# Attention row maxima: the first eight units of each head read a second copy of its queries and keys on the other 64 partitions

## The edit

Each head from 2 on is loaded twice. The copy (all keys, and the first 512 queries, which is what units 0 to 7 need) goes into the place of head h+1, on the other side than head h, as soon as the head that ran there before has done its scores. Units 0 to 7 read the copy; units 8 to 31 and the scores read the head's own place, which is loaded when the copy that stood there has been read by its units, one head later than before. GpSimd also waits for the copies before it overwrites what they are loaded from.

```diff
--- before.py
+++ after.py
@@ -52,6 +52,8 @@
 MAX_UNITS = 2 * TILES
 LEAD = 4
 EARLY = 2 * LEAD
+COPY_Q = EARLY // 2 * P
+FIRST_COPY = SIDES
 NEG_CYCLE = TILES - LEAD
 NEG_LOADS = 1
 CTX_BUFS = 2
@@ -143,6 +145,11 @@
 def neg_loaded(h):
 
     return (h // STACKS + 1) * NEG_LOADS * DMA
+
+
+def copied(h):
+
+    return h // SIDES * LOADS * DMA
 
 
 def stacked(h):
@@ -276,6 +283,7 @@
         quad_ready = sem("quad_ready")
 
         stack_in = [sem(f"stack_in{i}") for i in range(STACKS)]
+        copy_in = [sem(f"copy_in{i}") for i in range(SIDES)]
         ones_set = sem("ones_set")
         neg_in = [sem(f"neg_in{i}") for i in range(STACKS)]
         scores_ready = sem("scores_ready")
@@ -386,6 +394,19 @@
                 for part in range(PARTS):
                     yield from load_part(h, part, slice(0, SEQ))
 
+            def load_copy(h):
+
+                slot, side, row = slot_of(h + 1), h // QUAD % 2, h % QUAD * HEAD_DIM
+                q = cuts[row:row + HEAD_DIM, side, :, 0:COPY_Q]
+                k = cuts[QUAD_ROWS + row:QUAD_ROWS + row + HEAD_DIM, side, :, :]
+                first = 0
+                for a, reps in BAND_GROUPS:
+                    rows = stack_rows(h + 1, first * HEAD_DIM, reps * HEAD_DIM)
+                    first += reps
+                    sp.dma_start(q_stack[rows, slot, 0:COPY_Q].bitcast(F32), q[:, a:a + 1, :].broadcast_to([HEAD_DIM, reps, COPY_Q]))\
+                        .then_inc(copy_in[h % SIDES], DMA)
+                    sp.dma_start(k_stack[rows, slot, :].bitcast(F32), k[:, 0:reps, :]).then_inc(copy_in[h % SIDES], DMA)
+
             def store_raw(n):
 
                 _, g, t = WORK[n]
@@ -447,7 +468,7 @@
                     pass
             for n in range(BLOCKS, A_GROUPS):
                 load_x(n)
-            others = (x for h in range(1, QUAD) for x in load_stacks(h))
+            others = (x for h in range(1, QUAD - 1) for x in load_stacks(h))
             for n, (kind, g, t) in enumerate(WORK):
                 if kind == "qk" and g > 0:
                     store_raw(n)
@@ -455,6 +476,7 @@
                         next(others, None)
                     if (g, t) == (1, BLOCKS - 1):
                         load_raw(1)
+            load_copy(FIRST_COPY)
             load_neg(0)
             sp.wait_ge(evacuated, len(WORK) - BLOCKS)
             for b in range(BATCH):
@@ -478,11 +500,14 @@
                 load_neg(h + 1)
                 if h % QUAD == 0 and 2 + h // QUAD < QUADS:
                     load_raw(2 + h // QUAD)
-                if h + STACKS < ALL_HEADS:
+                later = h + STACKS - 1
+                if later < ALL_HEADS:
 
                     sp.wait_ge(scores_ready, item(h, TILES - 1, BLOCKS - 1) + 1)
-                    sp.wait_ge(quad_ready, (h + STACKS) // QUAD)
-                    for _ in load_stacks(h + STACKS):
+                    after(sp, quad_ready, later // QUAD)
+                    load_copy(later)
+                    sp.wait_ge(ring_filled, RING_BASE[h + 1])
+                    for _ in load_stacks(later):
                         pass
                 block, odd = divmod((h + 1 - FLIP_HEAD) * len(FLIP_CYCLES), TPB)
                 if not odd and 1 <= block <= POOL_BLOCKS:
@@ -562,8 +587,12 @@
 
                 pe.wait_ge(ring_freed, k + 1)
                 buf, qt, lo = h % STACKS, unit // 2, unit % 2 * 2 * TOK
-                rows, slot = stack_rows(h, 0, ROWS), slot_of(h)
-                if unit == 0:
+                copy = h >= FIRST_COPY and unit < EARLY
+                place = h + 1 if copy else h
+                rows, slot = stack_rows(place, 0, ROWS), slot_of(place)
+                if copy and unit == 0:
+                    pe.wait_ge(copy_in[h % SIDES], copied(h))
+                elif unit == (EARLY if h >= FIRST_COPY else 0):
                     pe.wait_ge(stack_in[buf], stacked(h))
                 if (h, unit) == (0, TILES):
                     pe.wait_ge(late_queries, LATE_QUERIES * DMA)
@@ -926,6 +955,8 @@
                 if g > 1:
                     for b in range(STACKS):
                         pool.wait_ge(stack_in[b], stacked((g - 2) * QUAD + b))
+                    for b in range(QUAD - SIDES, QUAD):
+                        pool.wait_ge(copy_in[b % SIDES], copied((g - 2) * QUAD + b))
                 pool.wait_ge(quad_step, base + 3)
                 pool.tensor_copy(cuts[:, g % 2, 0, :].bitcast(F32R), raw).then_inc(quad_step, 1)
 
```

## The program it belongs to

```python
q = hidden_states @ Wq + bq          # and k, v alike; 16 heads of 16
q = q * cos_pos + _rotate_half_interleaved(q) * sin_pos      # k alike
scores = jnp.einsum('bhqd,bhkd->bhqk', q, k) / jnp.sqrt(HD)
probs = jax.nn.softmax(scores, axis=-1)
ctx = jnp.einsum('bhqk,bhkd->bhqd', probs, v)
...
x = _layernorm(x + attention(x))
x = _layernorm(x + ffn(x))           # gated, with the previous token mixed in
```

## Where the time went without the edit

| | before |
|---|---|
| median of 3 runs | 1591.59 us (1590.88 to 1592.03) |
| profiled execution: time, span | 1590.1 us, 1588.2 us |
| TensorE matmul busy | 1572.4 us, 99% |
| VectorE busy | 1377.2 us, 87% |
| ScalarE busy | 1184.6 us, 75% |
| GpSimd busy | 294.2 us, 19% |
| granted TensorE clock | 0.999 |

### One profiled run, no edit

One profiled execution on the slowest core, in us unless ns is written; L12 is line 12 of the kernel. 1 busy time (PEld: TensorE's weight loads), 2 busy tenths in 40 slices (PEclk: granted clock), 3 DMA queues, 4 the chain that ended last, 5 costly groups with the idle time before them and its releaser, 6 DMA issues.

```text
span 1588.2 us, 32767 instructions
## 1 busy us (share of the span) xinstructions
PE 1572.4 (99%) x13748; PEld 669.1 (42%) x13748; DVE 1377.2 (87%) x1451; ACT 1184.6 (75%) x2173; POOL 294.2 (19%) x272
## 2 busy tenths in 40 slices
PE   9999999999999999999999999999999999999998
PEld 3344443444444444444444444444444444443475
DVE  4569999999999999999999999999999999998396
ACT  2237888877777778888777777778888777778745
POOL 3500221022102111022102210132102000000065
PEclk9999999999999999999999999999999999999999
DMA  7715111121112100221112111201111212000143
GB/s 229 226 60 173 19 21 22 22 75 22 22 22 75 22 12 12 50 46 22 22 22 74 22 22 22 70 9 19 22 21 22 35 22 35 2 2 2 28 94 119
DMA packets 67651, 73.02 MB, mean 46 GB/s; under 512 B 46544, under 2 KB 56144, under 8 KB 62736
## 3 DMA queue, kind: packets, MB, share of 16 engines
q1 hardware_dynamic: 66944, 70.15, 19.9%
q10 hardware_dynamic: 560, 0.79, 0.1%
HBM read 29.50 MB, written 14.16 MB: 27 GB/s over the span
## 4 chain that ended last, share of the span: by engine, by line
PE 98%; ACT 1%; DMA 0%; DVE 0%; issue 0%; SPq 0%; POOL 0%; POOLq 0%
PE pv_ps L590 36%; PE score_ps L638 33%; PE ring_ps L571 18%; PE score_ps L545 3%; PE ring_ps L610 2%; PE score_ps L720 2%; ACT probs L799 1%; PE score_ps L556 1%; PE pv_ps L545 1%; PE score_ps L704 1%; PE pv_ps L704 1%; PE ring_ps L556 0%; DMA w_v_s<-w_v 0%; PE pv_ps L556 0%; PE ring_ps L720 0%
## 5 line engine op out<-in xcount | busy, mean ns | idle before, releaser
L1097 DVE TENSOR_REDUCE tile_max<-ring_ps 128x1 f32<-128x1024 f32 x1024 | 1237.4, 1219 | 153.2 <-PE ring_ps L571 146.0
L799 ACT ACTIVATE probs<-score_ps 128x512 f32<-128x512 f32 x2048 | 1107.7, 595 | 282.4 <-PE score_ps L638 252.9
L638 PE MATMUL score_ps<-q_stack,k_stack 50*128 50x512 f32 x2048 | 793.9, 449 | 7.1 <-ACT probs L799 6.9
L571 PE MATMUL ring_ps<-k_stack,q_stack 48*128 48x512 f32 x2048 | 753.6, 430 | 0.0
L590 PE MATMUL pv_ps<-probs,v_aug 128*32 128x256 f32 x8192 | 649.0, 391 | 0.0
L638 PEld LDWEIGHTS score_ps<-q_stack,k_stack 50*128 50x128 f32 x2048 | 322.5, 185 | 442.0 <-ACT probs L799 412.1
L571 PEld LDWEIGHTS ring_ps<-k_stack,q_stack 48*128 48x128 f32 x2048 | 324.8, 185 | 28.1 <-issue 15.1
L590 PEld LDWEIGHTS pv_ps<-probs,v_aug 128*32 128x32 f32 x8192 | 166.1, 108 | 366.4 <-issue 244.7
L896 POOL TENSOR_TENSOR neg_cuts<-neg_max,zeros 128x16 fp32r<-128x16 f32 x31 | 6.8, 220 | 517.8 <-DVE neg_max L1070 517.8
L888 POOL TENSOR_TENSOR v_aug<-v_all,b_v_s 128x256 f32<-128x256 f32 x32 | 23.5, 736 | 424.0 <-PE pv_ps L590 415.6
L905 POOL TENSOR_TENSOR ctx_part<-ctx_turn,recip 128x256 f32<-128x256 f32 x32 | 20.1, 627 | 272.7 <-DVE recip L1124 272.7
(11 more groups left out here) (97 smaller groups left out, 444.7 us busy)
## 6 DMA issues: line engine op xcount, KB each, us to landing
q_stack<-rope SPq DMA_DIRECT2D x31, 256.0 KB, 4.6
k_stack<-rope SPq DMA_DIRECT2D x31, 256.0 KB, 6.4
qk_raw<-probs SPq DMA_DIRECT2D x28, 256.0 KB, 3.5
rope<-qk_raw SPq DMA_DIRECT2D x7, 1024.0 KB, 5.1
rope<-qk_raw SPq DMA_DIRECT2D x14, 512.0 KB, 6.4
q_stack<-rope SPq DMA_DIRECT2D x33, 128.0 KB, 5.4
k_stack<-rope SPq DMA_DIRECT2D x33, 128.0 KB, 5.0
xz<-x_tok SPq DMA_DIRECT2D x2, 2048.0 KB, 11.9
```

The source lines that it names most:

```text
L571: mm = pe.matmul(ring_ps[k % 2][:, c * TOK:(c + 1) * TOK], q_stack[rows, slot, qt * P:(qt + 1) * P], k_stack[rows, slot, lo + c * TOK:lo + ...
L638: mm = pe.matmul(score_ps[n % SCORE_BANKS][:, :], k_stack[rows, slot, kt * P:(kt + 1) * P], queries[:, j], start=True, stop=True)
L799: act.activation(probs[:, kt % 2, j, :], score_ps[n % SCORE_BANKS][:, :], ACT.Exp, scale=SCALE).then_inc(exps_done, 1)
L1097: dve.reduce_max(tile_max[:, h % 2, unit // 2, unit % 2:unit % 2 + 1], slot[:, :], AX.X)\
```

## On the chip

Change in run time: -7.1%.

| | before | after |
|---|---|---|
| median, us | 1591.24 (1590.6 to 1592.03) | 1478.59 (1478.36 to 1479.45) |
| after / before, 95% interval | | 0.9293 [0.9277, 0.9309] |
| profiled span, us | 1588.2 | 1476.6 |
| TensorE matmul busy, us | 1572.4 (99%) | 1461.0 (99%) |
| VectorE busy, us | 1377.2 (87%) | 1367.6 (93%) |

What follows compares the result with a forecast made beforehand. The prediction took VectorE and ScalarE to pace the attention stage, with VectorE's chain counting once its gaps close: 3.8 - 0.4 = 3.4 us a head, x 30 = 102 us, from 1591.6 to 1490 us, range 1484 to 1507.

Steps and rivals of the forecast that it cites:

- the gain per unit: Attention stage, first eight units of a head: reductions 1.70 us apart fall to 1.23, 0.47 us less each, 3.8 us a head.
- the transfers cost nothing: Four added transfers a head, read some 30 us after issue, a key transfer landing in 6.4 us: nothing counted.
- 0.4 us a head for the negated maximum and its transpose: VectorE's chain: 0.19 and 0.20 us hidden in the gaps become part of it, leaving 3.4 us net a head.
- The strongest way to slower: Late copy or maxima transfers: every head waits 6.4 us against 3.4 gained, +3.0 us x 30, 1682 us; slower given 0.03.

## Looking back

### Why the gain was larger than predicted

**Main cause of the measured outcome.** TensorE's own sequence of matmuls sets the pace of the attention stage. Where the two matmuls of a unit (the 1024 columns of which VectorE then takes a maximum) and the scores stand on opposite 64 partitions they run beside each other, and a half step (two scores, one unit, eight value matmuls) takes 1.236 us; on the same half they take turns and it takes 1.70 us. The copy turns the second kind into the first for eight units in each of 30 periods: 8 x 30 x 0.464 = 111.4 us of the 112.7 us measured (1591.24 to 1478.59 us). Two runs bear it out: with all copies loaded but none read, the kernel took 1590.93 us, the time of before; with four of the eight units reading the copy it took 1535.35 us, half of the gain.

**Right: the gain per unit.** The prediction took 1.70 - 1.23 = 0.47 us a unit from VectorE's timeline. Measured with four of the eight units reading the copy: 55.9 us / 120 = 0.466 us. The subtraction came out for another reason than the one given. The 1.23 us was called VectorE's pace and is TensorE's pitch; VectorE alone can go faster, as shown below.

**Right: the transfers cost nothing.** The transfers grew from 70.15 to 84.90 MB, 0.5 MB a head, and the time with the copies unread was 0.9997 [0.9988, 1.0007] of before.

**Wrong: 0.4 us a head for the negated maximum and its transpose.** The prediction said that VectorE paces once the gaps are gone, so that 0.19 + 0.20 us which had stood in the gaps would lengthen each head. They cost nothing: from one head to the next it is 3.71 us less, 8 x 0.464, with nothing taken off. 0.39 x 30 = 11.7 us is the whole difference between 1490 and 1478.6; without this term the prediction's own sum gives 1591.6 - 30 x 8 x 0.47 = 1478.8 us. VectorE does not pace: with its reductions halved (512 of the 1024 columns) the kernel took 1478.66 us, the same, and the reductions still started 1.24 us apart. The other side of the test agrees: with one more VectorE operation of 0.33 us a head the kernel took 1479.06 us, while four more 512-column matmuls a head for TensorE cost 30.5 us, 0.238 us each.

**How the row misled.** Fourteen reductions in 17.23 us without an idle gap look like an engine at its limit. But a row joins operations whose waits are too short to show, and 1.23 us was TensorE's pitch. VectorE's own pace stood in the same timeline of before, right behind the transpose of a head's result, where VectorE is late: four reductions span 4.59 us, so they start (4.59 - 1.22) / 3 = 1.12 us apart. The other rows of before that speak against VectorE are those of the last head but one. Its last four steps have no units at all, VectorE then does nothing for 5.40 us, and ScalarE still repeats four exponentials every 2.47 us, two half steps of 1.236:

```profile
855.81 4.59 DVE L1097 TENSOR_REDUCE tile_max<-ring_ps 128x1 f32<-128x1024 f32 x4
...
1453.99 2.26 ACT L799 ACTIVATE probs<-score_ps 128x512 f32<-128x512 f32 x4 [0.21 <-PE score_ps L638]
1456.46 2.26 ACT L799 ACTIVATE probs<-score_ps 128x512 f32<-128x512 f32 x4 [0.21 <-PE score_ps L638]
...
1460.14 0.72 DVE L1119 STREAM_TRANSPOSE ctx_turn<-pv_ps 128x512 f32<-128x512 f32 x1 [5.40 <-PE pv_ps L590]
```

**The slack is real but short.** Four more VectorE operations a head, 0.33 us each, cost 30.5 us in all when they stand in a row, the same four spread over a head's steps 2.4 us. VectorE, at 1.12 us a reduction when it is late, regains about 0.11 us a unit on TensorE's 1.236; with the four in a row TensorE had to wait for it and lost 1.0 us at one place in each head, which it could not regain.

**Not an overlooked limit of ScalarE.** With both the exponentials and the reductions halved the kernel took 1470.22 us, 8.4 us less. TensorE's half step stayed at 1.236 us. What went is its wait for an exponential at each head's start, 0.21 us in the trace: its idle time before score matmuls fell from 7.2 to 0.4 us in all. That wait also accounts for a head's 39.75 us in place of 16 x 2.473 = 39.57.

**The strongest way to slower** was a landing that every head waits for, 1682 us. No such wait exists: the key transfers land in 5.1 us and are read some 30 us after issue, and with everything loaded but the copies unread the time was that of before.

### What to carry to other kernels

An engine that shows no gaps may still be paced by another one: compare its start-to-start pitch with the pitch of its first operations where it is late, and look for a stretch in which it has nothing to do. If the step takes the same time there, it is not the limit, and its small operations must not be charged. Where TensorE's sequence is the limit, moving matmuls with a contraction of 48 rows onto the idle half of the array, beside others of 50 rows, was worth their full pitch here (0.235 us for 512 columns). A second copy of the operands was a cheap way to get there: 14.75 MB more moved, at no cost in time.

### What the runs showed of the hardware that was not expected

- With the value matmuls halved in width the kernel became slower, 1906.86 to 1961.71 us: the granted clock fell to 0.50 in the first head, right after TensorE had waited for VectorE, and stayed there. With the same short matmuls and VectorE's reductions halved as well, the clock stayed at 1.00 and the kernel took 1262.0 us. TensorE had the same matmuls in both, so it is not their number or width alone. The second kernel's TensorE was not without a pause either: between 148 and 152 us it was busy 3.80 of 4.00 us, and its clock stayed at 1.00. What brings the clock down stays open.
- A pitch depends on what stands beside it. A 512-column matmul of 48 rows behind another of its kind starts 0.23 to 0.24 us later, but 0.34 us passes behind the first one after value matmuls of 128 rows, and 0.32 us before the next group of those. The Trainium skill's page "TensorEngine Tiling (Array Packing)" (Tiling Modes, Key Properties) says that a change of the tiling mode drains TensorE; the longer pitches at both ends of the group agree in kind, but that the change of mode is their cause was not tested apart. Grouping the value matmuls to have fewer changes did not pay, for another reason (1583.33 us, ScalarE without scores).
- Operations that follow each other at once start closer together than they are long. Four of ScalarE's exponentials of 512 columns, 0.60 us each, span 2.06 us with the value matmuls grouped, so they start 0.49 us apart. VectorE's reductions of 1024 columns, 1.22 us each, start 1.12 us apart when VectorE is late.
